# Four staging buffers and loads three tiles ahead in a weight preparation that runs between attention steps

**Trace summary.** The page is one execution under the profiler, slowest core; times in us unless marked ns, Lnnn a source line. Parts: engine busy times, 40 slices in busy tenths (PEclk is TensorE's granted clock), DMA queues, the critical chain, the costliest instruction groups (busy, mean ns, idle before and its releaser), DMA issues.

```text
span 8636.6 us, 55722 instructions; the slowest of 8 cores (8547.9 to 8636.6 us)
## 1 busy us (share of the span) xinstructions
PE 5290.3 (61%) x17938; PEld 1918.8 (22%) x17938; DVE 2865.0 (33%) x4730; ACT 1131.1 (13%) x2132; POOL 0.2 (0%) x4
## 2 busy tenths in 40 slices
PE   1565656565565655565663288778887765565664
PEld 0121212121121212222321122222222222222231
DVE  2433343333433332132231234333343432132331
ACT  0102111110102010010110022112211120010110
POOL 0000000000000000000000000000000000000000
PEclk9787777777777777788887678777788887788887
DMA  3213131222313112344444200000000012344444
GB/s 91 85 49 72 44 98 47 67 54 60 84 46 76 37 56 66 102 142 150 143 147 166 66 11 14 16 16 10 15 13 16 9 44 66 100 143 139 144 144 161
DMA packets 781180, 649.72 MB, mean 75 GB/s; under 512 B 516448, under 2 KB 713312, under 8 KB 764512
## 3 DMA queue, kind: packets, MB, share of 16 engines
q1 hardware_dynamic: 780896, 646.15, 26.7%
HBM read 469.89 MB, written 75.50 MB: 63 GB/s over the span
## 4 chain that ended last, share of the span: by engine, by line
PE 46%; DMA 23%; DVE 20%; issue 6%; ACT 3%; SPq 1%; DVEq 1%; ACTq 0%
PE bank L160 45%; DMA wdsb<-wdT_sc 4%; DVE rls L209 3%; DMA pterT<-pter 3%; DMA pw<-Wd 2%; DMA pw<-Wu 2%; DMA pw<-Wg 2%; ACT abuf L171 2%; DMA otl_b<-otl_sc 2%; DVE stat L204 2%; SPq L143 1%; DMA XqT<-xqtm 1%; DMA XT_lo<-xlo 1%; DMA XT_hi<-xhi 1%; DVE pterf L182 1%
## 5 line engine op out<-in xcount | busy, mean ns | idle before, releaser
L171 ACT ACTIVATE abuf<-bank,negC 128x512 f32<-128x512 f32 (+3 forms) x1664 | 836.3, 603 | 4005.3 <-DVE bank L188 3164.3
L160 PE MATMUL bank<-abuf,vp 128*65 128x512 f32 x2560 | 1321.4, 678 | 0.0
L160 PE MATMUL bank<-XT_hi,apwh 128*128 128x512 bf16 x1536 | 505.0, 496 | 924.1 <-DVE apwl L193 746.2
L160 PE MATMUL bank<-klp,khl 128*128 128x512 bf16 x1280 | 522.9, 409 | 852.1 <-ACT abuf L171 829.2
L160 PE MATMUL bank<-wdsb,hqT 128*128 128x512 bf16 x2048 | 501.9, 404 | 618.2 <-DMA wdsb<-wdT_sc 618.0
L160 PE MATMUL bank<-wgsb,XqT 128*128 128x512 bf16 x2048 | 502.1, 390 | 292.3 <-DMA wgsb<-wgT_sc 291.3
L209 DVE RECIPROCAL rls<-bank 1x512 f32<-1x512 f32 x128 | 429.5, 3355 | 579.1 <-PE bank L160 577.7
L160 PEld LDWEIGHTS bank<-abuf,vp 128*65 128x65 f32 x2560 | 390.3, 157 | 897.2 <-issue 896.9
L160 PE MATMUL bank<-qlo,khp 128*128 128x512 bf16 x1280 | 529.5, 414 | 0.0
L160 PE MATMUL bank<-wusb,XqT 128*128 128x512 bf16 x2048 | 497.5, 387 | 26.6 <-DVE htsb L188 26.6
L160 PEld LDWEIGHTS bank<-XT_hi,apwh 128*128 128x128 bf16 x1536 | 178.8, 121 | 1254.6 <-issue 1200.9
(11 more groups left out here) (84 smaller groups left out, 3429.0 us busy)
## 6 DMA issues: line engine op xcount, KB each, us to landing
wdsb<-wdT_sc SPq DMA_DIRECT2D x128, 1024.0 KB, 5.2
wgsb<-wgT_sc SPq DMA_DIRECT2D x64, 1024.0 KB, 6.4
wusb<-wuT_sc SPq DMA_DIRECT2D x64, 1024.0 KB, 9.3
pw<-Wg SPq DMA_DIRECT2D x64, 512.0 KB, 4.3
pw<-Wu SPq DMA_DIRECT2D x64, 512.0 KB, 4.4
pw<-Wd SPq DMA_DIRECT2D x64, 512.0 KB, 4.8
x_tm<-x SPq DMA_DIRECT2D x2, 8192.0 KB, 29.6
xrd<-x SPq DMA_DIRECT2D x32, 512.0 KB, 5.2
```

Source lines behind the costliest of these rows:

```text
L160: e.matmul(o, l, r, start=a, stop=b),
L171: e.activation(o, i, f, bias=b, scale=s, accum_out=a),
```

**Old kernel.**

| | us |
|---|---|
| median of 2 timed runs | 8830.27 (8827.27 to 8833.27) |
| the profiled execution's own time | 8638.37 |
| its span on core 7, the slowest | 8636.6 |
| spans of the eight cores | 8547.9 to 8636.6 |
| PE busy | 5290.3 (61%) |
| DVE (VectorE) busy | 2865.0 (33%) |
| ACT (ScalarE) busy | 1131.1 (13%) |
| chain that ended last | PE 46%, DMA 23%, DVE 20% |
| mean granted TensorE clock, cores 0-3 / 4-7 | 0.803 / 0.791 |

**Reference program.**

```python
def _weight_quant(w):                       # w_gate, w_up: [4096, 1024], w_down: [1024, 4096]
    scale = 1.0 / jnp.clip(jnp.mean(jnp.abs(w)), 1e-05)
    wq = jnp.clip(jnp.round(w * scale), -1.0, 1.0) / scale
    return w + jax.lax.stop_gradient(wq - w)
def _bitlinear(x, w):
    return jnp.einsum('bsi,oi->bso', _act_quant(x), _weight_quant(w))

# attention, x is [16, 2048, 1024]
scores = SCALE * jnp.einsum('bqhd,bkhd->bhqk', q, k) + MASK_PENALTY * causal
out = jnp.einsum('bhqk,bkhd->bqhd', jax.nn.softmax(scores, axis=-1), v)
x = _layernorm(x + out.reshape(b, s, 1024) @ Wr)
# feed-forward
x = _layernorm(x + _bitlinear(silu(_bitlinear(x, w_gate)) * _bitlinear(x, w_up), w_down))
```

**Change tried.** The weight preparation gets four staging buffers of 128x1024 f32 in place of two. In each of its two passes, the first three loads are issued at the start, and the load of tile i+3 is issued ahead of the VectorE work on tile i, where before the load of tile i was issued right ahead of the work on tile i. Number and size of the loads and all VectorE work are the same.

```diff
-            wbuf=[al("pw0", [128, mx], F32), al("pw1", [128, mx], F32)],
+            wbuf=[al(f"pw{i}", [128, mx], F32) for i in range(4)],
...
-        self.prep_state = {"t_use": [None, None], "t_gcol_free": None}
+        self.prep_state = {"t_use": [None] * 4, "t_gcol_free": None}
...
-                for rr in range(nch * (cols // ceff1)):
+                n1 = nch * (cols // ceff1)
+                t_lds = {}
+
+                def issue1(rr):
                     r, cf = divmod(rr, cols // ceff1)
-                    b = rr % 2
-                    t_ld = self.dma(wbuf[b][:, 0:ceff1],
...
+                    b = rr % 4
+                    t_lds[rr] = self.dma(wbuf[b][:, 0:ceff1],
...
+                                         waits=[t_use[b]])
+                for rr in range(min(3, n1)):
+                    issue1(rr)
+                for rr in range(n1):
+                    if rr + 3 < n1:
+                        issue1(rr + 3)
+                    b = rr % 4
                     if rr == 0:
                         t_acc = self.reduce(acc, wbuf[b][:, 0:ceff1], ALU.add,
-                                            absval=True, waits=[t_ld])
+                                            absval=True, waits=[t_lds[rr]])
...
-                for r in range(nch):
-                    for cf in range(ncf):
-                        b = (r * ncf + cf) % 2
-                        t_ld = self.dma(
...
+                def issue2(idx):
+                    r, cf = divmod(idx, ncf)
+                    b = idx % 4
+                    t_lds2[idx] = self.dma(
+                        wbuf[b][:, 0:ceff],
...
+                        waits=[t_use[b]])
+                for idx in range(min(3, n2)):
+                    issue2(idx)
+                for idx in range(n2):
+                    r, cf = divmod(idx, ncf)
+                    if True:
+                        if idx + 3 < n2:
+                            issue2(idx + 3)
+                        b = idx % 4
                         t1 = self.ts(terf[:, 0:ceff], wbuf[b][:, 0:ceff],
                                      gcol, MAGIC, ALU.mult, ALU.add,
-                                     waits=[t_ld, t_g, t_terf_free])
+                                     waits=[t_lds2[idx], t_g, t_terf_free])
```

More of the change, by code:

```diff
@@ L316, in prep_weight_gen @@
                 ceff1 = min(cols, 1024)
-                for rr in range(nch * (cols // ceff1)):
+                n1 = nch * (cols // ceff1)
+                t_lds = {}
+                def issue1(rr):
                     r, cf = divmod(rr, cols // ceff1)
-                    b = rr % 2
-                    t_ld = self.dma(wbuf[b][:, 0:ceff1],
-                                    w_in[r * 128:(r + 1) * 128,
-                                         cf * ceff1:(cf + 1) * ceff1],
-                                    waits=[t_use[b]])
+                    b = rr % 4
+                    t_lds[rr] = self.dma(wbuf[b][:, 0:ceff1],
+                                         w_in[r * 128:(r + 1) * 128,
+                                              cf * ceff1:(cf + 1) * ceff1],
+                                         waits=[t_use[b]])
[5 more added lines that the diff above has]
+                    b = rr % 4
                     if rr == 0:
                         t_acc = self.reduce(acc, wbuf[b][:, 0:ceff1], ALU.add,
-                                            absval=True, waits=[t_ld])
+                                            absval=True, waits=[t_lds[rr]])
                     else:
                         t_r = self.reduce(acc2, wbuf[b][:, 0:ceff1], ALU.add,
-                                          absval=True, waits=[t_ld, t_acc])
+                                          absval=True,
+                                          waits=[t_lds[rr], t_acc])
                         t_acc = self.tt(acc, acc, acc2, ALU.add, waits=[t_r])
@@ L362, in prep_weight_gen @@
                 nchc = ceff // 128
-                for r in range(nch):
-                    for cf in range(ncf):
-                        b = (r * ncf + cf) % 2
-                        t_ld = self.dma(
[L367 to L370, removed]
+                n2 = nch * ncf
+                t_lds2 = {}
+                def issue2(idx):
[3 more added lines that the diff above has]
+                        wbuf[b][:, 0:ceff],
+                        w_in[r * 128:(r + 1) * 128,
+                             cf * ceff:(cf + 1) * ceff],
+                        waits=[t_use[b]])
[7 more added lines that the diff above has]
+                        b = idx % 4
                         t1 = self.ts(terf[:, 0:ceff], wbuf[b][:, 0:ceff],
                                      gcol, MAGIC, ALU.mult, ALU.add,
-                                     waits=[t_ld, t_g, t_terf_free])
+                                     waits=[t_lds2[idx], t_g, t_terf_free])
                         yield
```

**Estimate beforehand.** It took VectorE's 940.7 us of waits for weight loads as holding up the first attention. 826 - 230 - about 50 gave roughly 545 us gained; 8830 - 545 = 8285 us, 8 in 10 between 8170 and 8410 us.

**Outcome.** The edit saved 7.8% of the run time.

| | before | after |
|---|---|---|
| median of all timed runs, us | 8734.56 (10 runs, 8582.13 to 8833.27) | 8078.15 (11 runs, 7933.08 to 8245.01) |
| ratio to before | | 0.9216, 95% interval 0.9126 to 0.9307 |
| the profiled execution's own time, us | 8638.37 | 7917.39 |
| mean granted TensorE clock of the cores in it | 0.789 to 0.804 | 0.825 to 0.831 |

In many runs of both kernels one or both groups of four cores ran at a lower granted clock and took longer; the ratio leaves these out. The 8827.27 and 8833.27 us known at the time of the prediction lie about 200 us above the four lowest of before (8582.13 to 8658.57 us).

The account below looks back on a forecast made before the run.

Parts of the forecast that it names:

- a ceiling of 826 us: First attention: 2965 us with the weight preparation less 2139 us without it, the most the change could gain.
- 230 us for VectorE's work on the path: First attention: of 329 us of VectorE's own preparation work, 70% stays exposed, the rest hides behind long value products.
- about 50 us for what would be left of the waits: First attention: cost still paid for VectorE's remaining waits, subtracted from the 826 us; 60 us of waits estimated left.
- The direction and the mechanism: First attention: loads three tiles ahead make 940.7 us of VectorE waits nearly vanish; faster by over 2% given 0.95.
- the 60 us estimated: Both passes: waits left in all, some 3 us wherever two quantising passes fall into one group of pieces.
- The share of VectorE's work taken as exposed, 70%: First attention: part of VectorE's 329 us of preparation work not hidden behind the long value products, 230 us.
- The fear that the whole wait would move to the transposition: Quantising pass: transposition held by the new load, wait moves to the pter pass, about 8800 us; within 2% given 0.04.
- The base: Whole kernel: 8830 us as time before the change, from which the 545 us gain was subtracted.

Follow-up runs that it names:

- one kernel run twice: Only the quantising pass loads three tiles ahead into four buffers, the mean pass as in the kernel before; 8265.51 us first, 0.940 of before when run again.

**Why the direction was right and the gain about 140 us too small (545 us forecast, 689 us on core 3).**

**The main cause.** The time fell because VectorE no longer stands still for a weight load in the middle of an attention step, where TensorE's next scores hang on it. On core 7 its waits for the preparation's transfers fell from 940.7 to 141.1 us (9.5 and 47.4 us on loads, 84.2 us on transpositions). What did it is the order in SyncE's queue: with the old two buffers and each load one tile ahead the first attention took 2436 us on core 3, against 2979 us before and 2328 us after, 543 of the 651 us. Four buffers with the loads at their old place took 2877 us on core 7, 88 of 628 us.

**Why buffers could not do it.** In the quantising pass a load stood in the queue behind the transposition of the tile before, and that waits for VectorE's last pass over it. With four buffers in that order VectorE's wait for the loads stayed at 735.0 us, against 752.3 us before, and SyncE stood 722.6 us (734.4 before) for VectorE in front of the transpositions. The Trainium skill, "DMA: Bandwidth & Descriptors", section "Anatomy of one DMA", states that DMA engines do not wait on semaphores and that a wait is spent on the issuing sequencer; the trace agrees, with these 722.6 us on SyncE. Part of the order is the program's own choice: its helper makes each transposition wait until all transfers issued before it have landed, and each later transfer until the transposition has landed. What the loads would do in a queue of their own, or without this fence, was not run.

**What was forecast.** 8285 us, 545 us less than before, from three terms: a ceiling of 826 us (the first attention, which carries the preparation, less the second, which does not), less 230 us for VectorE's work on the path, less about 50 us for what would be left of the waits.

**The step that failed is the ceiling.** It was read on core 7, 2965 - 2139 us, "at equal TensorE busy time". The busy times were equal (1738 and 1729 us) because core 7's second attention ran at a lower granted clock, 0.82, while core 3 of the same execution showed 0.88, 1641 us of busy time and 2054 us. With the preparation moved behind the first attention, that attention took 2055 us on core 7 and 2056 us on core 3, at 0.88 and with 1643 us of busy time. So 84 us of the 2139 us were lost, and 85 us of busy time with them. The ceiling was 2965 - 2055 = 910 us on core 7 and 2979 - 2056 = 923 us on core 3, 97 us above the term.

**The clock is part of the ceiling.** Before, TensorE stood still for up to 29.8 us at a score bank, and behind such pauses it works at the lower of its two levels. A stretch of the kernel before on core 7 shows it, first by the matmuls ahead of and behind a pause of 13.35 us:

```profile
1047.10 0.38 PE L160 MATMUL bank<-qlo,khp 128*128 128x512 bf16 x1
1060.83 0.58 PE L160 MATMUL bank<-klp,khl 128*128 128x512 bf16 x1 [13.35 <-ACT abuf L171]
1061.21 0.63 PE L160 MATMUL bank<-qlo,khp 128*128 128x512 bf16 x1
```

Fifteen pauses of 10.5 to 23.8 us between 600 and 1520 us of that trace look alike: 0.38 us for the last matmul ahead, 0.58 or 0.59 us for the first behind. The same pause in windows: the pause, the time right behind it, and the time after that (columns: window, us, busy time and count of PE, PEld, DVE, ACT, POOL, then granted clock, DMA share, GB/s):

```profile
1044.00:1060.80 16.80, 3.41 (x14) 0.80 (x11) 7.19 (x9) 3.23 (x6) 0.00 (x0) 0.69 0.26 63
1060.80:1067.00 6.20, 6.17 (x9) 1.53 (x10) 3.96 (x7) 2.19 (x6) 0.00 (x0) 0.50 0.06 14
1067.00:1078.00 11.00, 10.93 (x34) 3.08 (x32) 1.24 (x2) 4.74 (x8) 0.00 (x0) 0.98 0.40 99
```

For 6.2 us the granted clock is 0.50, the 1.2 GHz level, though TensorE is busy throughout; then 0.98, close to 2.4 GHz. The Trainium skill, "TensorE: Matmul & The Clock Gate", section "Part 1: The HAM clock gate", says that the idle array falls to the half rate and activity releases it; the trace agrees in both directions, with 0.50 behind the pause and 0.98 after it. Over the whole first attention of core 3 nearly the same matmuls took 1746.93 us before, 1700.19 us after, and 1643.68 us with no pieces between the steps: 103 of the 923 us. The forecast had no term for this; it hid in a comparison of two busy times that came out equal by chance.

**What held.** The direction and the mechanism: the waits on loads nearly vanished, and only part of them had cost TensorE time. The two other terms together, 280 us, meet the 2328 - 2056 = 272 us measured on core 3, but their parts are not shown, and the agreement is in part luck. The waits left on VectorE were 141.1 us on core 7, more than twice the 60 us estimated. If each microsecond left costs what each removed one did (628 us of attention for 799.6 us of waits on core 7), they cost about 111 us and not 50, which leaves about 171 us of the 282 us on that core for VectorE's work and not 230: an estimate, in which the two errors nearly cancel. The share of VectorE's work taken as exposed, 70%, was measured by no run. The fear that the whole wait would move to the transposition did not come true: 84.2 us moved. With the preparation run by itself a tile of the quantising pass took 8.2 us (median) with a load between two transpositions and 6.0 us without; between attention steps there is time for it.

**The base.** The sum was subtracted from 8830 us, the two timed runs then known. The four lowest timed executions of before beside the result took 8582 to 8659 us, and four later ones 8562 to 8633 us. Against the two lowest of the changed kernel, 7933.08 and 7964.70 us (mean 7949), the forecast of 8285 us is 336 us too high. About 205 us of that is the base (8830 against 8625 us, the mean of those first four), about 131 us the gain. As a ratio the base drops out almost wholly: 545 of 8830 is 0.938; measured was 0.9216, interval 0.9126 to 0.9307. Most of this difference is the ceiling's 97 us (0.011 of 8580). Another 37 us of core 3's gain lie in the two stages behind the attentions (1773 to 1746 us, 1610 to 1600 us), which the change does not touch; the first of these stages varies from 1746 to 1773 us between kernels and cores, the execution at the lowest clock (1811 and 1813 us) apart, so no cause is claimed for them.

**What to carry to other kernels.**

Where one in-order queue issues loads and also transfers that wait for the consumer, look at what stands ahead of a load in the queue before adding buffers: here one tile of lead with the two buffers already there brought 83% of the gain in the attention. A background job that is cut into pieces between steps of the main work should not begin a piece whose input is still on its way: most of such a wait is paid by the main work, here 628 us of the attention for 799.6 us of VectorE's waits. When a stage with a cost is compared with one without it, compare it on several cores and look at the granted clock of each: equal busy times at different work histories are a warning, not a confirmation.

**What the runs showed of the hardware.**

TensorE's granted clock over the first attention goes with how much it is made to stand still, with nearly the same instructions on it: 0.77 with 941 or 842 us of VectorE waits, 0.82 with 279 to 318 us, 0.84 with 141 us and 0.88 with none, with 1738 and 1742, 1700 to 1704, 1706 and 1643 us of busy time on core 7. The clock is a mean over the stretch, pauses included, so what it costs is read from the busy time. A change from one execution to the next is as large: one kernel run twice spent 1803 and 1717 us of TensorE time in the same stage on core 3, at 0.76 and 0.81, and its first attention took 2536 and 2446 us. A comparison of single executions can be off by the whole size of such an effect.

A load of 512 KB between two transpositions, each of which the program makes wait for everything before it, made a cycle of 8.2 us a tile (median of 84), against 6.0 us for the nine tiles without a load. In the tile shown it was 3.1 us from the transposition's issue to the store's, 0.4 us to the load's and 5.3 us from there to the next transposition. The median time from issue to landing of these loads was 5.3 us in that pass over the last weight, against 4.8 us (pw<-Wd) in the page of before.
